# Gathered attention stage of an eight-stage kernel: a semaphore for each gather, groups of scales of other sizes, and other lags for masks, keys and new statistics

### What does this kernel compute?

```python
x = x + _L2_ffn_ref(_layernorm(x, axis=-1), ...)
x = x + _L3_xattn_ref(_layernorm(x, axis=-1), ctx_1024, ctx_1024, mask_BxSxS2_ik1, gamma, beta)

def _L3_xattn_ref(q, k, v, mask, gamma, beta):
    logits = jnp.einsum('bsd,btd->bst', q, k) / jnp.sqrt(jnp.asarray(d_k, q.dtype))
    logits = jnp.where(mask == 0, jnp.asarray(NEG, logits.dtype), logits)
    attn = jax.nn.softmax(logits, axis=-1)
    x = jnp.einsum('bst,btd->bsd', attn, v)
    mu = jnp.mean(x, axis=-1, keepdims=True)
    var = jnp.mean(jnp.square(x - mu), axis=-1, keepdims=True)
    xhat = (x - mu) * jax.lax.rsqrt(var + EPS)
    return xhat * gamma + beta
```

### What was edited?

Each gather counts on one of eight semaphores by its own number, where groups of eight gathers shared one of two; VectorE waits for one gather and GpSimd for the gather eight before. Groups of scales were 8 tiles for x and 16 for the output and the new x; they become 4, 4, 8, 8, ... for x and 16, 16, 16, 8, 8 for the others, and a group's chain starts one step after its last statistics. Operations of lags 11 to 20 act on the first eight tiles four steps sooner. Masks are asked for at lag -4 (2 before) and, within a step, after keys and values; they are turned into biases at lag 6 (11 before). Keys are asked for at lag 5 (8 before). Statistics of the new x are taken eight steps later, at lag 52, and for the last 16 tiles VectorE makes the last addition, which GpSimd made. The groups of lines with `which.` in VectorE's loop all change in the same manner, and one of each kind is shown.

```diff
 
+    def of_size(self, size):
+
+        self.mean, self.diff, self.var, self.root, self.den_eps = (self.tmp[:, j, 0:size] for j in range(5))
+
     def behind(self, dve, n, k):
         wait(dve, self.step, self.turn * n + self.head + k)
 
-    def moments(self, dve, u, n):
-        mean_e, m2_e, mean_o, m2_o = (self.stats(u)[:, :, j] for j in (1, 2, 4, 5))
+    def moments(self, dve, u, size, n):
+        self.of_size(size)
...
     GR, GO = 8, 16
-    LAST, AHEAD = 20, 24
+    X_SIZES, O_SIZES = (4, 4) + (8,) * (NT // 8 - 1), (16,) * (NT // 16 - 1) + (8, 8)
+    EARLY, HOLD, LATE, NORM = 4, 8, 16, 10
+    LAST, AHEAD, FETCHES = 20, 24, 8
...
-            gathered = [sem(f"gathered{q}") for q in range(2)]
+            gathered = [sem(f"gathered{q}") for q in range(FETCHES)]
...
+            slot = lambda v, sizes: lambda u, size: v[:, u % GO:u % GO + size, :]
+            groups = lambda v: lambda u, size: v[:, u:u + size]
+            of_x = RootScales(name + "_x", sems, slot(xs, X_SIZES), tmp, groups(c.rstd), groups(c.nmr), scales_made,
                               1.0 / (P * scale * scale), EPS / (scale * scale))
...
             def at(i, lag):
-                if 0 <= i - lag < NT:
-                    yield i - lag, (i - lag) % RING
+                u = i - lag
+                if NORM < lag <= LAST and u < 2 * EARLY:
+                    u = u + EARLY if u < EARLY else NT
+                if 0 <= u < NT:
+                    yield u, u % RING
 
             def group_at(i, lag, size=GR):
                 if 0 <= i - lag < NT and (i - lag) % size == 0:
                     yield i - lag, (i - lag) // size
 
+            def sized_at(i, lag, sizes):
+
+                u = 0
+                for n, size in enumerate(sizes):
+                    if i == u + size - 1 + lag:
+                        yield u, size, n
+                    u += size
+
+            def group_of(t, sizes):
+                return next(n for n, u in enumerate(itertools.accumulate(sizes)) if t < u)
+
...
-                for i in range(NT + LAST):
-                    for u, n in group_at(i, 2):
-                        wait(sp, mb_made, n)
-                        sp.dma_start(m_raw[:, :, :], mask[u * P:(u + GR) * P, :].rearrange("(t p) k -> p t k", p=P)
-                                     ).then_inc(m_loaded, 16)
-                    for u, s in at(i, 8):
+                for i in range(-4, NT + LAST):
+                    for u, s in at(i, 5):
                         wait(sp, s_done, u - 3)
                         sp.dma_start(kT[:, s, :], ctxT[:, u * P:(u + 1) * P]).then_inc(k_loaded[s], 16)
                     for u, s in at(i, 12):
                         wait(sp, o_done, u - 3)
                         sp.dma_start(v[:, s, :, 0:P], ctx_dram[u * P:(u + 1) * P, :].rearrange("(b t) d -> t b d", b=B2)
                                      ).then_inc(v_loaded[s], 16)
+                    for u, n in group_at(i, -4):
+                        wait(sp, mb_made, n)
+                        sp.dma_start(m_raw[:, :, :], mask[u * P:(u + GR) * P, :].rearrange("(t p) k -> p t k", p=P)
+                                     ).then_inc(m_loaded, 16)
 
             @block.gpsimd
             def _(pool):
                 pool.memset(v[:, :, :, P:P + 1], 1.0).then_inc(ones_made, 1)
                 for i in range(-AHEAD, NT + 44):
                     for t, q in at(i, -AHEAD):
-                        n = t // GR
-                        if t % GR == 0 and n >= 2:
-                            pool.wait_ge(gathered[n % 2], 16 * GR * (n // 2))
+                        if t >= FETCHES:
+                            pool.wait_ge(gathered[t % FETCHES], 16 * (t // FETCHES))
                         pool.indirect_dma_start(r.xhat[:, t, :], None, r.sorted_y,
                                                 bass.IndirectOffsetOnAxis(ap=r.place[:, t:t + 1], axis=0)
-                                                ).then_inc(gathered[n % 2], 16)
+                                                ).then_inc(gathered[t % FETCHES], 16)
...
-                        pool.wait_ge(x_based, n + 1)
-                        pool.tensor_tensor(x4, x4, o4, ALU.add).then_inc(x_new, 1)
+                        if u < NT - LATE:
+                            pool.wait_ge(o_scaled, n + 1)
+                            pool.wait_ge(x_based, n + 1)
+                            pool.tensor_tensor(x4, x4, o4, ALU.add).then_inc(x_new, 1)
 
             @block.tensor
             def _(pe):
...
                     for u, s in at(i, 11):
-                        wait(act, scales_made, u // GR + 1)
+                        wait(act, scales_made, group_of(u, X_SIZES) + 1)
                         wait(act, xT_done, u - 3)
                         act.activation(xhat[:, s, :], c.x[:, u, :], ACT.Identity, bias=c.nmr[:, u:u + 1],
...
-                for i in range(NT + 47):
-                    for u, n in group_at(i, 8):
-                        wait(dve, x_stats, u + GR)
-                        of_x.moments(dve, u, n)
-                    for u, n in group_at(i, 36, GO):
-                        wait(dve, o_stats, u + GO)
-                        of_o.moments(dve, u, n)
-                    for u, n in group_at(i, 60, GO):
-                        wait(dve, x_new_stats, u + GO)
-                        of_new.moments(dve, u, n)
-                    for which, lag, size in ((of_x, 9, GR), (of_o, 37, GO), (of_new, 61, GO)):
-                        for u, n in group_at(i, lag, size):
-                            which.squared(dve, n, 0)
...
+                for i in range(NT + 48 + HOLD):
+                    for u, size, n in sized_at(i, 1, X_SIZES):
+                        wait(dve, x_stats, u + size)
+                        of_x.moments(dve, u, size, n)
+                    for u, size, n in sized_at(i, 21, O_SIZES):
+                        wait(dve, o_stats, u + size)
+                        of_o.moments(dve, u, size, n)
+                    for u, size, n in sized_at(i, 45 + HOLD, O_SIZES):
+                        wait(dve, x_new_stats, u + size)
+                        of_new.moments(dve, u, size, n)
+                    for which, lag, sizes in ((of_x, 2, X_SIZES), (of_o, 22, O_SIZES),
+                                              (of_new, 46 + HOLD, O_SIZES)):
+                        for u, size, n in sized_at(i, lag, sizes):
+                            which.squared(dve, u, size, n, 0)
...
                     for u, s in at(i, 0):
-                        wait(dve, gathered[u // GR % 2], 16 * GR * (u // GR // 2 + 1))
+                        wait(dve, gathered[u % FETCHES], 16 * (u // FETCHES + 1))
...
-                    for u, n in group_at(i, 11):
...
+                    for u, n in group_at(i, 6):
                         wait(dve, m_loaded, 16 * (n + 1))
                         dve.tensor_scalar(mb[:, u:u + GR, :], m_raw[:, :, :], 0.0, MASKED, ALU.is_equal, ALU.mult
                                           ).then_inc(mb_made, 1)
                     for u, s in at(i, 39):
                         if u % GT < GT - 1:
                             continue
-                        wait(dve, o_scales, u // GO + 1)
+                        wait(dve, o_scales, group_of(u, O_SIZES) + 1)
                         dve.tensor_scalar(o_all[:, u, 0:P], o_all[:, u, 0:P], o_rstd[:, u:u + 1], o_nmr[:, u:u + 1],
                                           ALU.mult, ALU.add).then_inc(o_normed_dve, 1)
-                    for u, s in at(i, 44):
-                        wait(dve, x_new, u // GT + 1)
+                    for u, n in four_at(i, 44):
+                        if u >= NT - LATE:
+                            x4 = c.x[:, u:u + GT, :]
+                            wait(dve, o_scaled, n + 1)
+                            wait(dve, x_based, n + 1)
+                            dve.tensor_tensor(x4, x4, o_all[:, u:u + GT, 0:P], ALU.add).then_inc(x_new_late, 1)
+                    for u, s in at(i, 44 + HOLD):
+                        if u >= NT - LATE:
+                            wait(dve, x_new_late, (u - NT + LATE) // GT + 1)
+                        wait(dve, x_new, min(u, NT - LATE - 1) // GT + 1)
                         dve.bn_stats(c.stats[:, u, :], c.x[:, u, :]).then_inc(x_new_stats, 1)
                 dve.wait_ge(new_scales, NT // GO)
 
```

More of the change, by code:

```diff
@@ L1873, in __init__ @@
                                                                                        eps, den)
-        self.mean, self.diff, self.var, self.root, self.den_eps = (tmp[:, j, :] for j in range(5))
+        self.tmp = tmp
         self.step = sems(name + "_step")
@@ L1877, in __init__ @@
         self.turn = self.head + 13
+    def of_size(self, size):
+        self.mean, self.diff, self.var, self.root, self.den_eps = (self.tmp[:, j, 0:size] for j in range(5))
     def behind(self, dve, n, k):
         wait(dve, self.step, self.turn * n + self.head + k)
-    def moments(self, dve, u, n):
```

(140 more changed lines are left out.)

### What did one profiled run look like?

How to read it: one execution, slowest core, us unless ns; L and a number is a source line. 1 busy time by engine, 2 the same in 40 slices (tenths; PEclk the granted TensorE clock), 3 DMA queues, 4 the chain that set the end, 5 groups by cost and what they waited for, 6 DMA issues and landing times. The chain is left out here.

```text
span 2166.8 us, 87133 instructions
## 1 busy us (share of the span) xinstructions
PE 1911.1 (88%) x32111; PEld 1455.0 (67%) x32111; DVE 1633.7 (75%) x3631; ACT 1366.3 (63%) x3729; POOL 1103.6 (51%) x1286
## 2 busy tenths in 40 slices
PE   4999987989999979999989995999993973799998
PEld 3777754757777758888866663787772431577776
DVE  5888877866777768888856677677664786599998
ACT  3777776656555546666545554567772753599997
POOL 4666632862323315555567772755776754233332
PEclk9999996999999989999999997999997555799999
DMA  4211111000000011000001110113442520000000
GB/s 118 50 47 48 49 36 49 11 7 18 13 15 13 15 56 55 0 0 0 0 25 33 32 30 12 49 57 104 144 144 69 147 73 22 2 17 15 15 15 21
DMA packets 174358, 87.98 MB, mean 41 GB/s; under 512 B 70892, under 2 KB 168840, under 8 KB 174216
## 3 DMA queue, kind: packets, MB, share of 16 engines
q1 hardware_dynamic: 161576, 62.31, 10.7%
q0 software_dynamic: 7296, 21.38, 3.4%
q10 hardware_dynamic: 5344, 2.43, 0.5%
HBM read 66.13 MB, written 19.93 MB: 40 GB/s over the span
## 5 line engine op out<-in xcount | busy, mean ns | idle before, releaser
L1453 POOL TENSOR_TENSOR L1f_hl<-L1f_h,L1f_hh 128x512 fp32r<-128x512 f32 x128 | 167.2, 1307 | 126.2 <-DVE L1f_hh L1465 126.2
L1414 ACT ACTIVATE L1f_h<-L1f_H,L1f_w_b 128x512 f32<-128x512 f32 x192 | 132.3, 690 | 103.7 <-PE L1f_H L884 98.3
L383 POOL TENSOR_TENSOR L1a_wide<-L1a_flat,head_of_row 128x512 f32<-128x512 f32 x64 | 66.6, 1041 | 199.8 <-ACT L1a_flat L579 157.4
L383 POOL TENSOR_TENSOR L3f_wide<-L3f_flat,head_of_row 128x512 f32<-128x512 f32 x64 | 66.7, 1042 | 190.2 <-PE L3f_S L451 167.7
L1465 DVE CAST L1f_hh<-L1f_h 128x512 fp32r<-128x512 f32 x192 | 127.8, 673 | 31.7 <-ACT L1f_h L1414 30.6
L605 DVE TENSOR_REDUCE L1a_mx<-L1a_S 128x16 f32<-128x1024 f32 x64 | 78.4, 1225 | 80.0 <-PE L1a_S L451 80.0
L1800 ACT ACTIVATE L2f_both_act<-L2f_both_A 128x512 f32<-128x512 f32 x114 | 68.3, 599 | 93.1 <-PE L2f_both_G L884 92.4
L1831 DVE TENSOR_TENSOR L2f_both_h<-L2f_both_G,L2f_both_act 128x512 f32<-128x512 f32 x114 | 78.2, 686 | 64.1 <-ACT L2f_both_act L1800 63.6
L383 POOL TENSOR_TENSOR L0a_wide<-L0a_flat,head_of_row 128x512 f32<-128x512 f32 x64 | 66.6, 1040 | 86.9 <-ACT L0a_xhat L592 78.8
L605 DVE TENSOR_REDUCE L0a_mx<-L0a_S 128x16 f32<-128x1024 f32 x64 | 78.4, 1225 | 40.4 <-PE L0a_S L451 40.4
L1737 POOL TENSOR_TENSOR L2f_both_hl<-L2f_both_h,L2f_both_hh 128x512 fp32r<-128x512 f32 x66 | 85.5, 1297 | 31.4 <-ACT L2f_both_hh L1805 26.7
(11 more groups left out here) (520 smaller groups left out, 6813.8 us busy)
## 6 DMA issues: line engine op xcount, KB each, us to landing
L0a_mask_raw<-mask SPq DMA_DIRECT2D x256, 32.0 KB
sorted_x<-L1f_zero SPq DMA_DIRECT2D x4, 1408.0 KB, 12.3
L2f_both_xhat<-sorted_x SPq DMA_DIRECT2D x22, 256.0 KB, 4.0
sorted_y<-L2f_both_y_out SPq DMA_DIRECT2D x22, 256.0 KB, 4.0
L0a_ctxT<-ctx_T SPq DMA_DIRECT2D x64, 64.0 KB
L1a_ctxT<-ctx_T SPq DMA_DIRECT2D x64, 64.0 KB
L1a_mask_raw<-mask SPq DMA_DIRECT2D x256, 0.1 KB
L2a_ctxT<-ctx_T SPq DMA_DIRECT2D x64, 64.0 KB
```

The costliest lines, as they stand in the source:

```text
L383: pool.tensor_tensor(wide[:, s], flat[:, s, :].rearrange("p (b n) -> p b n", b=B2).unsqueeze(2).broadcast_to([P, B2, 4, S]), c.head_of_row ...
L1414: act.activation(h[:, q % 3, :], psH[:, q % 2, :], ACT.Relu, bias=b1[:, q:q + 1]).then_inc(h_kept, 1)
L1453: pool.tensor_tensor(hl[:, q % 3, :], h[:, q % 3, :], hh[:, q % 3, :], ALU.subtract).then_inc(hl_pool, 1)
```

### What were the times without the change?

| what | value |
|---|---|
| time, median of 3 (lowest to highest) | 2164.16 us (2163.58 to 2165.5) |
| the profiled execution: its time, its span | 2168.49 us, 2166.8 us |
| mean granted clock over the span | 0.92 |
| granted clock from 1680 to 1840 us | 0.50 |
| first gather issued in L3a | 1651.7 us |
| last output matmul of L3a begins | 1807.4 us |
| last scale of L3a is made | 1838.6 us |
| one turn of TensorE's loop near 1705 us, from scores to scores | 1.70 us |
| issue of one tile of keys, of values on the sync queue there | 0.34, 0.61 us |
| VectorE in 1740 to 1760 us, busy | 17.21 of 20 us |

### Faster or slower?

The kernel needs nearly the same time, 0.38% more.

The changed kernel takes 2172.47 us, median of 9 (2170.21 to 2174.14), against 2163.74 us before, median of 9 (2162.2 to 2165.5). The ratio is 1.0038, with a 95% interval of 1.0027 to 1.0048: it is slower by 8.7 us. The prediction was 2160 us and faster by 0.2%.

The account below looks back on a forecast made before the run. The prediction took the third attention stage as bound in turn by its gathers, its per-tile loop at a granted clock of 0.50 and a serial tail. Terms of -1 us at the loop's end and -4 in the tail gave 2160 us, range 2143 to 2176.

Parts of the forecast that it names:

- this mechanism: Third attention stage's loop: keys u+7 go ahead of values u, asked one step before use, not four; 26 us lost.
- the value load: Loop, after a score group and the key issue: loading the values was allowed 2.2 us, below the gather's 2.5.
- two steps: Loop: key issue 0.4, value load 2.2 and following work 1.77 make 4.4 us per two steps, 2.2 a step.
- the loop: Third attention stage's per-tile loop: outputs end near 1806 us against 1807 before, counted as -1 us.
- the tail: Last output to last scale, 31 us before: groups of eight and adds on VectorE should save 4 us.
- the strongest way to the other side: Loop: a value load of 2.6 us or more beside the masks makes the step 2.4 us and gives 2170 us.
- The head: Stage's start, bound by gathers: VectorE reaches tile 8's maximum, needing gather 22, about 1682 us, 11 us sooner.
- the eight held steps: Loop: new statistics taken eight steps later remove VectorE's 11.16 us wait for POOL.
- a hidden load: Loop: if the value load hides, the loop ends near 1794 us and the time is about 2146 us.

### Why the kernel became slower, and what of the prediction held

**The main cause.** The change made the kernel slower by 8.7 us (ratio 1.0038, 1.0027 to 1.0048) because asking for keys three steps sooner put the values in line behind them. The sync queue works in program order: keys of tile u+7 wait for the scores of tile u+3, and values of tile u come after them, one step before the output that needs them, where it had been four. TensorE then idled about 29 us in front of its output matmuls (58.0 us counted on its two rows, against 0.6 before). Shown from three sides: with only the keys' lag put back for tiles 8 to 63 the kernel took 2153.96 us; with the two requests exchanged, so that values go first and keys keep the new lag, 2153.6 us; and the old kernel with the keys' new lag alone took 2184.1 us, 20.8 above the old one. With the wait removed, the rest of the change gains 9 to 10 us over the kernel before (by the intervals, 6 to 13), which the one lag more than took back.

**The prediction named this mechanism and sized it too small; the value load is the term that failed.** It said that two steps would take 4.4 us: 0.4 for the key issue, 2.2 for the value load and 1.77 for the work after it, so 2.2 us a step. Measured near 1710 us, the same three terms are 0.43, 2.59 and 1.78, together 4.79 us, or 2.40 a step. Over the 49 turns from 1682.1 to 1802.4 us it was 2.45 a step. So the load was the low part: 2.59 us from the start of its issue (1708.09) to the output it released (1710.68), where 2.2 had been set below the gather's measured 2.5. The Trainium skill, in "DMA: Bandwidth & Descriptors", section "Anatomy of one DMA — SWDGE (gpsimd) path", gives about 2.0 us fixed plus bytes over 436 GB/s for DMAs issued by GpSimd, which makes an estimate of 2.15 for 64 KB. This load is issued by the sync engine, with gathers, keys and masks beside it, and the trace shows 2.59 to its use; the trace decides.

The prediction had the loop end 1 us sooner than before; measured from the stage's start (the last copy of the stage ahead) it ended 7.4 us later (169.8 us against 162.4). That is some 8.4 us of the 12.5 by which the time missed 2160; the tail below is another 4.5, and the two make up the miss within half a microsecond. The loop alone turned the sign: even with the 4 us gain in the tail that was forecast, 7.4 us later is more than it could repay. The case of "2.6 us or more, 2170 us", called the strongest way to the other side, is what happened. With the load at the nearest measured row, 2.5, the same sum has the loop end some 5 us later than before and the kernel about 1 us slower, which is no gain.

**The head was right.** The prediction said 11 us sooner for the maximum of tile 8, through one semaphore per gather and scales after four tiles, with gather 22 as the last thing it needs. It came 10.1 us sooner in the stage (38.1 us after its start against 48.2), 0.67 us after gather 22 was used. The first output came 13.4 us sooner. No run took these parts of the change one by one.

**The held statistics.** It was said that the eight held steps remove the 11 us wait of VectorE for GpSimd's first new sum. They do so only in the slow loop. That sum ends 97.8 us after the stage's start both before and after the change (near 1737.8 us in the changed kernel), and also with the keys' lag put back: GpSimd has 64 gathers at 1.25 us and seven additions ahead of it. In that last kernel the loop arrives early and VectorE waits 9.84 us there. So a hidden load does not give the 2146 us that the prediction had for it but 2153.96. Of the 8 us between them 4.5 lie in the tail, which did not shrink, and some 2 in the loop, which ended 151.1 us after the stage's start where the prediction's 1794 is 149.0. Without the held steps the changed kernel took 2176.3 us, so in the slow loop they are worth some 4 us.

**The tail was wrong.** The tail is the stretch from the last output to the last scale. The prediction took off 4 us from it for smaller last groups and for additions on VectorE, with no rows behind the number; the tail went from 31.4 to 31.9 us. What it forgot is that a fifth group is a fifth chain of scales: it stands alone in VectorE's order, 1833.99 to 1837.3, 3.3 us. With the new statistics in four groups again, and the rest as changed, the tail was 29.0 us and the kernel took 2168.72 us. The additions and the smaller last group of the output together thus gained about 2.4 us (31.4 to 29.0), and the extra chain took 2.9 back.

**What stays open.** The parts of the 9 to 10 us of gain (gathers, early tiles, masks, held steps, additions on VectorE) were not taken apart in a loop without the new wait. Why a step takes 2.45 us over the whole loop, 0.05 more than near 1710 us, was not traced further. Why an execution enters the stage at 1640 or 1645 us was not looked into; it falls in code that the change leaves alone.

### What carries over to other kernels?

When a request moves forward in an in-order queue, ask what it waits for, and what stands behind it: the wait of the early request becomes the wait of every later one, and a prefetch of one tensor can take the lead away from another. Give each load its lead in steps, and compare it with the load time of a measured row, not one below it; a load with two steps of lead gave the same time here as one with four, though 10.6 us of waits were left in front of the outputs (on the two rows) against 1.1, because a later wait for GpSimd took them up. More and smaller groups shorten what follows the last group only if the fixed chain of each group fits in a gap.

### What did the runs show of the hardware?

Some of VectorE's operations last until the end of a GpSimd addition or multiplication beside them. In the changed kernel an addition that takes 0.34 us alone took 3.23, and ended at 1736.70 with the second of two GpSimd operations (1735.35 + 1.20 = 1736.55):

```profile
1733.47 3.23 DVE L2155 SCALAR_TENSOR_TENSOR x_all<-L2f_w_xhat_all,L2f_w_w_routed,x_all 128x128 f32<-128x128 f32 x1
1734.13 1.28 POOL L2053 TENSOR_TENSOR x_all<-x_all,L3a_w_beta 128x512 f32<-128x512 f32 x1
1735.35 1.20 POOL L2059 TENSOR_TENSOR L3a_o_all<-L3a_o_all,L3a_w_gamma 128x512 f32<-128x512 f32 x1
```

The Trainium skill, in "SBUF — State Buffer", section "SBUF: two separate sides", describes this, for VectorE operations with two inputs in SBUF among others, as an exclusive lock on a port pair shared by VectorE and GpSimd: whichever operation starts first has it for the whole instruction, and the other is blocked. The trace agrees in that the time is a wait to GpSimd's end and not a slowing in proportion. It does not show the rule of who goes first: VectorE's addition is recorded as starting 0.66 us ahead of the first of the two GpSimd operations, and it outlasts both. The kernel before has such operations too (a chain operation of 1.89 us from 1708.82, beside GpSimd's 1709.38 + 1.28 = 1710.66). They do not by themselves make the kernel slower: with the same additions in place and the values' lead restored, it was 9 to 10 us faster than before.
